# Graph attention edges: operands of the long vector instructions move from SBUF to PSUM

## The chip, the cores and the metric

One core of one Trainium2 chip runs the whole program in one launch. The metric is the device time of one execution in microseconds (us); of several runs of a kernel the median is given. The core has five engines that run side by side: TensorE (PE; its weight loads are PEld), VectorE (DVE), ScalarE (ACT), GpSimd (POOL) and SyncE (SP). A gather through a list of row numbers is issued by GpSimd, which spends its own time on each.

## The reference

A graph network on 6250 nodes with 256 features and 106250 edges (sorted by destination, self loops included), followed by a block of sliced attention. The change lies in the two graph attention layers, whose core is:

```python
feat = (h @ W.T).reshape(-1, H, HID)            # H = 4 heads, HID = 64
el = jnp.einsum('nhd,hd->nh', feat, attn_l)
er = jnp.einsum('nhd,hd->nh', feat, attn_r)
e = jax.nn.leaky_relu(el[src] + er[dst], NEG_SLOPE)
m = jax.ops.segment_max(e, dst, num_segments=N)
ex = jnp.exp(e - m[dst])
den = jax.ops.segment_sum(ex, dst, num_segments=N)
a = ex / jnp.maximum(den[dst], 1e-09)
out = jax.ops.segment_sum(a[:, :, None] * feat[src], dst, num_segments=N)
```

All of it is float32 here. Ahead of the layers stands an encoder (embedding, two dense layers, a layer norm), and behind them the sliced attention and the output product; the change touches neither.

## The kernel before

`edges` runs once for each layer. The edges, padded to 106496, are cut into 832 tiles of 128 edges, 26 batches of 32 tiles, and the batches alternate between two sets of buffers. A tile's edges lie on the 128 partitions.

**GpSimd** (L791 to L806) gathers, for each tile, the 128 rows of its source nodes (264 floats each: the features and the two attention terms) from a table in device memory into `rows`, one indirect DMA for each tile (L803), 32 in a batch. The row numbers stand in SBUF, in `idx_now`. For the batch after next it overwrites tiles that VectorE has to have scaled first: at every fourth tile it waits for `scaled_ready`.

**VectorE** (L808 to L1028) does two things, interleaved. For each pair of tiles of the present batch it makes `window` (L941: a one-hot matrix, the row 0..127 in `iota` compared with each edge's position `rel`), multiplies the gathered features by the edge weights `wt` into `scaled` (L945), and mends one column of the sums of each tile (`fix`, L955, two instructions a tile). Between these stand the steps of `prep`, the softmax of the next batch: a matrix of 128 x 128 (tile and head on the partitions, edges along the row), on which it adds `er` (L832), applies the leaky maximum (L836), scans for the running maximum forth and back (L841, L846), subtracts (L872, L877), scans the sums (L881, L886), inverts (L924) and gives the weights (L928). Where in a batch each step stands is written out by hand in the dictionary at L934; `index` (L813) copies the row numbers for the batch after next.

**TensorE** multiplies each tile's `scaled` by its `window` into a ring of four PSUM banks `p_part` (L1138), and in `prep` turns matrices: the attention terms into `p_e` (L1089) and the weights into `p_w` (L1118).

**ScalarE** copies the ring into the accumulator (L1065), picks the attention terms of the next batch once all 32 gathers have landed (`el`, L1037), takes the exponentials (L1043), and copies the turned weights from `p_w` to `wt` (L1047) and the fade factors (L1051) into SBUF.

So a batch closes on itself: gathers of a batch landed, `el`, the turn into `p_e`, L832, the rest of `prep`, scaling of that batch; and the scaling frees the buffers for gathers two batches on.

Of the kernel before, what the change touches and what calls it, by code (L numbers as in the profile page):

```python
# [5 lines left out]
ALU = mybir.AluOpType  # L6
# [8 lines left out]
P = 128  # L15
# [6 lines left out]
TPB = 32  # L22
# [654 lines left out]
def edges(c, layer):  # L677
# [8 lines left out]
    with ExitStack() as ctx:  # L686
# [17 lines left out]
        e0 = sb("e0", [BP, P])  # L704
        e = sb("e", [BP, P])
        run_max = sb("run_max", [BP, P])
        node_max = sb("node_max", [BP, P])
        full_max = sb("full_max", [BP, P])
        down = sb("down", [BP, P])
        prob = sb("prob", [BP, P])  # L710
        run_sum = sb("run_sum", [BP, P])
        node_sum = sb("node_sum", [BP, P])
        full_sum = sb("full_sum", [BP, P])
        inverse = sb("inverse", [BP, P])
# [12 lines left out]
        fade_t = sb("fade_t", [BP, TPB])  # L727
        wt = two("wt", [P, BP])
        fades = two("fades", [P, 2, TPB])
# [37 lines left out]
        with nc.Block() as block:  # L767
# [41 lines left out]
            def _(dve):  # L809
# [5 lines left out]
                def prep(b, q):  # L815
# [14 lines left out]
                    def add():  # L830
                        dve.wait_ge(prep_by_pe, by_pe(b, "eT"))
                        V.tensor_tensor(e0[:], p_e[0:BP, 0:P], er[q][:], ALU.add).then_inc(prep_by_dve, 1)  # L832

                    def leak():
                        after("e0")
                        V.scalar_tensor_tensor(out=e[:], in0=e0[:], scalar=SLOPE, in1=e0[:], op0=ALU.mult,  # L836
                                               op1=ALU.max).then_inc(prep_by_dve, 1)

                    def forth():
                        after("leak")  # L840
                        V.tensor_tensor_scan(run_max[:], cut[:, 0:P], e[:], -BIG, ALU.add,  # L841
                                             ALU.max).then_inc(prep_by_dve, 1)
# [27 lines left out]
                    def full():  # L870
                        after("carry")
                        V.scalar_tensor_tensor(out=full_max[:], in0=fst[:], scalar=carry[:], in1=node_max[:],  # L872
                                               op0=ALU.add, op1=ALU.max).then_inc(prep_by_dve, 1)

                    def shift():
                        after("full_max")
                        V.tensor_tensor(down[:], e[:], full_max[:], ALU.subtract).then_inc(prep_by_dve, 1)  # L877

                    def sum_forth():
                        dve.wait_ge(prep_by_act, by_act(b, "prob"))  # L880
                        V.tensor_tensor_scan(run_sum[:], same[:, 0:P], prob[:], 0.0, ALU.mult,  # L881
                                             ALU.add).then_inc(prep_by_dve, 1)
# [6 lines left out]
                    def ends_():  # L889
                        V.tensor_scalar(ends[:, 0, :], c.is_tile[:], run_sum[:, P - 1:P], None, ALU.mult)  # L890
                        V.tensor_scalar(ends[:, 1, :], c.is_tile[:], alpha[:], None, ALU.mult).then_inc(prep_by_dve, 1)
# [21 lines left out]
                    def sum_full():  # L913
                        after("carry_sum")
                        V.scalar_tensor_tensor(out=full_sum[:], in0=in_first[:], scalar=carry_sum[:], in1=node_sum[:],
                                               op0=ALU.mult, op1=ALU.add).then_inc(prep_by_dve, 1)

                    def guard():
                        after("full_sum")
                        V.tensor_scalar(full_sum[:], full_sum[:], 1e-9, None, ALU.max).then_inc(prep_by_dve, 1)  # L920

                    def invert():
                        after("guard")
                        V.reciprocal(inverse[:], full_sum[:]).then_inc(prep_by_dve, 1)  # L924

                    def weigh():
                        after("inverse")
                        V.tensor_tensor(weight[:], prob[:], inverse[:], ALU.mult).then_inc(prep_by_dve, 1)  # L928

# [34 lines left out]
                def batch(b, q, ahead, more=False):  # L964
# [4 lines left out]
                    for p in range(DUOS):  # L969
                        k = b * DUOS + p  # L970
                        old = 2 * k - 2
                        if p == 0:
                            if not known_below(b, 1):
                                at = bases(old, 2)
                        elif p % 4 == 1:
                            at = bases(old, 8 if p + 4 <= DUOS else 2 * (DUOS - p))
                        to = (q, p + 1) if p + 1 < DUOS else (1 - q, 0)
                        of = (q, 2 * p - 2) if p > 0 else (1 - q, TPB - 2)
                        scales = ahead or p + 1 < DUOS
                        fixes = p > 0 or not known_below(b, 1)  # L980
                        u = 2 * ((p - 1) % 4) if p > 0 else 0
                        if scales:
                            make_window(k + 1, *to)
# [28 lines left out]
                dve.wait_ge(cleared, 3 if layer == 1 else 2)  # L1012
# [6 lines left out]
                make_window(0, 0, 0)  # L1019
                dve.wait_ge(prep_by_act, by_act(0, "fades"))  # L1020
# [10 lines left out]
            def _(act):  # L1031
                A = nc.scalar.activation

                def prep(b, q):
# [5 lines left out]
                    def probs():  # L1040
                        act.wait_ge(prep_by_dve, by_dve(b, "down"))
                        A(alpha[:], full_max[:, 0:1], ACT.Exp, bias=carry[:], scale=-1.0)
                        A(prob[:], down[:], ACT.Exp).then_inc(prep_by_act, 1)  # L1043

                    def copy_weights():
                        act.wait_ge(prep_by_pe, by_pe(b, "turn"))
                        A(wt[q][:], p_w[:, 0:BP], ACT.Copy).then_inc(prep_by_act, 1)  # L1047

                    def copy_fades():
                        act.wait_ge(prep_by_pe, by_pe(b, "fades"))  # L1050
                        A(fades[q][:].rearrange("p a t -> p (a t)"), p_fade[:, 0:2 * TPB],  # L1051
                          ACT.Copy).then_inc(prep_by_act, 1)
                    return {3: pick, 15: probs, 28: copy_weights, 29: copy_fades}

# [16 lines left out]
                act.sem_inc(copied, RING)  # L1071
                act.wait_ge(cleared, 2)
                for _, step in sorted(prep(0, 0).items()):
# [8 lines left out]
            def _(pe):  # L1082
                M, T = nc.tensor.matmul, nc.tensor.transpose

                def prep(b, q):
                    def eT():
                        pe.wait_ge(prep_by_act, by_act(b, "el"))
                        pe.nop(nofuse=True)
                        T(p_e[0:BP, 0:P], el[:], c.ident[:]).then_inc(prep_by_pe, 1)  # L1089

# [759 lines left out]
```

## Time and profile before

| | us |
|---|---|
| median of 3 runs | 3407.27 |
| lowest and highest run | 3405.19, 3411.24 |
| the profiled execution, its own time | 3405.21 |
| span from its first to its last instruction | 3403.4 |

| engine | busy us | share of the span |
|---|---|---|
| TensorE | 2137.2 | 63% |
| VectorE | 2167.2 | 64% |
| GpSimd | 2039.8 | 60% |
| TensorE weight loads | 1683.4 | 49% |
| ScalarE | 1056.1 | 31% |

These shares are means over stages that have different limits. The encoder fills the first 540 us, the edges of layer 1 stand from 540 to 1728, the node features for layer 2 are made up to 1800, the edges of layer 2 stand from 1803 to 2988, and the rest closes the program. Each stage has to be read by itself: which engine has no idle time there that another engine ends.

### The profile page before, as it was taken

Reading aid. Unit: us, or ns where it says so; the run is one execution under the profiler, and the core shown is the slowest. Engines: PE = TensorE matmul, PEld = TensorE weight load, DVE = VectorE, ACT = ScalarE, POOL = GpSimd, SP = SyncE. Lnnn points to the kernel's source line nnn. Section 1 sums busy time; section 2 is a strip of 40 time slices with the busy share of each in tenths; the row PEclk is TensorE's granted clock in tenths of the full one; section 3 lists DMA queues with packets and bytes.
Section 4 is the critical chain, followed back from the end, with each engine's and each line's share of the span. In section 5 each row is a group of like instructions: output and inputs, shape, how many; then the busy total and the mean of one; then the engine's idle time right before and its main releaser. Section 6 shows DMA issues by size and latency. Waiting matters only on the chain. (4 is left out here: it accounts for less than half of the span.)

```text
span 3403.4 us, 60889 instructions
## 1 busy us (share of the span) xinstructions
PE 2137.2 (63%) x10978; PEld 1683.4 (49%) x10978; DVE 2167.2 (64%) x8245; ACT 1056.1 (31%) x2779; POOL 2039.8 (60%) x1977
## 2 busy tenths in 40 slices
PE   3899991455555555565580455565555555659979
PEld 2566661344444444554460344554444445526658
DVE  2677773566666766666652566666666666867742
ACT  0455551222333333332330222233322333323313
POOL 0122225777777777777447777777777777304523
PEclk7899996687888888777895777777778888859979
DMA  6111113333333333333224333333333333152002
GB/s 119 38 45 45 45 43 116 103 102 102 101 101 103 104 104 101 104 105 104 69 77 129 101 102 102 104 104 106 103 103 103 103 104 103 50 162 65 0 15 74
DMA packets 178782, 303.20 MB, mean 89 GB/s; under 512 B 55647, under 2 KB 121441, under 8 KB 178066
## 3 DMA queue, kind: packets, MB, share of 16 engines
q0 software_dynamic: 84864, 228.80, 25.1%
q1 hardware_dynamic: 92434, 72.56, 7.4%
q14 instruction: 184, 1.51, 0.1%
q8 instruction: 20, 0.33, 0.0%
q10 hardware_dynamic: 1280, 0.01, 0.0%
HBM read 268.12 MB, written 33.08 MB: 89 GB/s over the span
## 5 line engine op out<-in xcount | busy, mean ns | idle before, releaser
L803 POOL DMA_INDIRECT rows<-table,idx_now x1664 | 1752.3, 1053 | 507.2 <-issue 476.1
L1138 PE MATMUL p_part<-window,scaled 128*128 128x128 f32 x6656 | 1186.7, 328 | 435.5 <-DVE scaled L945 328.8
L1138 PEld LDWEIGHTS p_part<-window,scaled 128*128 128x128 f32 x6656 | 1004.3, 228 | 576.7 <-ACT acc L1065 293.4
L1065 ACT ACTIVATE acc<-p_part 128x254 f32 x1664 | 638.5, 384 | 1057.1 <-PE p_part L1138 981.1
L945 DVE TENSOR_TENSOR scaled<-rows,wt 128x512 f32<-128x512 f32 x832 | 564.4, 678 | 24.0 <-ACT fades L1051 23.9
L955 DVE SCALAR_TENSOR_TENSOR acc<-acc,fades,p_part 128x1 f32 x3328 | 555.1, 206 | 14.1 <-issue 10.6
L1089 PE MATMUL p_e<-ident,el 128*128 128x128 f32 x52 | 23.2, 447 | 635.5 <-ACT el L1037 635.5
L832 DVE TENSOR_TENSOR e<-p_e,er_now 128x128 f32<-128x128 f32 x52 | 15.2, 292 | 588.0 <-PE p_e L1089 588.0
L941 DVE TENSOR_TENSOR window<-iota,rel 128x256 f32<-128x256 f32 x832 | 343.4, 413 | 48.5 <-issue 32.9
L1089 PEld LDWEIGHTS p_e<-ident,el 128*128 128x128 f32 x52 | 9.5, 182 | 647.2 <-issue 647.2
L463 POOL DMA_INDIRECT er_start<-fe,start_i x49 | 49.4, 1008 | 307.8 <-DVE fe L548 307.8
L1037 ACT ACTIVATE el<-rows 128x128 f32<-128x128 f32 x52 | 16.1, 309 | 681.8 <-DMA rows<-table,idx_now 681.8
L1436 POOL TENSOR_TENSOR low<-logit,top 128x512 f32<-128x512 f32 x49 | 51.2, 1044 | 228.4 <-DVE top L1400 228.4
L637 PE MATMUL p_z<-w1a,xnT 128*128 128x512 f32 x392 | 186.8, 599 | 0.5 <-ACT xnT L583 0.5
L654 PE MATMUL p_fe<-fused,yT 128*128 128x264 f32 x784 | 182.6, 386 | 2.6 <-ACT yT L598 2.6
L598 ACT ACTIVATE yT<-p_zT,ln_b,ln_g 128x128 f32<-128x128 f32 x392 | 147.8, 467 | 52.1 <-PE p_zT L646 52.1
L654 PEld LDWEIGHTS p_fe<-fused,yT 128*128 128x128 f32 x784 | 145.1, 190 | 25.4 <-ACT yT L598 2.8
L455 POOL DMA_INDIRECT rows<-in_dst,tile_i x49 | 47.3, 964 | 118.5 <-DVE tile_i L499 104.5
L637 PEld LDWEIGHTS p_z<-w1a,xnT 128*128 128x128 f32 x392 | 71.4, 192 | 66.8 <-issue 64.5
L1511 PE MATMUL p_sum<-sxn,sw 128*128 128x257 f32 (+1 forms) x392 | 93.3, 381 | 1.9 <-POOL sw L1440 1.9
L1194 POOL DMA_INDIRECT er_start<-fe,start x49 | 48.3, 985 | 77.0 <-DVE fe L1208 64.8
L1702 POOL TENSOR_TENSOR xb<-x,b_out 128x256 f32<-128x256 f32 x49 | 35.6, 728 | 98.1 <-DVE y L1734 49.9
(237 smaller groups left out, 2532.8 us busy)
## 6 DMA issues: line engine op xcount, KB each, us to landing
rows<-table,idx_now POOLq DMA_INDIRECT x1664
table<-fe SPq DMA_DIRECT2D x98, 132.0 KB, 1.8
x_rows<-jx SPq DMA_DIRECT2D x49, 128.0 KB, 2.3
x<-x_rows SPq DMA_DIRECT2D x49, 128.0 KB, 2.1
x<-in_x SPq DMA_DIRECT2D x48, 128.0 KB, 2.1
jx<-in_x SPq DMA_DIRECT2D x48, 128.0 KB, 2.5
out<-y SPq DMA_DIRECT2D x48, 128.0 KB, 1.7
dst_i<-in_dst_seq SPq DMA_DIRECT2D x52, 65.0 KB, 3.0
```

The source lines that it names most:

```text
L463: nc.gpsimd.indirect_dma_start(out=d["er_start1"], out_offset=bass.IndirectOffsetOnAxis(ap=start_i[q][0:n, :], axis=0), in_=fe[q][0:n, D + ...
L598: a = A(yT[q][:, k * P:(k + 1) * P], p_zT[:, h, i * P:(i + 1) * P], ACT.Relu, bias=c.ln_b[:, k:k + 1], scale=c.ln_g[:, k:k + 1])
L637: M(p_z[q][:, h, :], xnT[q][:, k * P:(k + 1) * P], c.w1a[:, k, cols], start=k == 0, stop=False)
L654: m = M(p_fe[:, 0:ROW], yT[q][:, k * P:(k + 1) * P], c.fused[:, k, :], start=k == 0, stop=k == 7)
L803: nc.gpsimd.indirect_dma_start(out=rows[q][:, s, :], out_offset=None, in_=d[f"table{layer}"], in_offset=bass.IndirectOffsetOnAxis(ap=idx_n ...
L941: V.tensor_tensor(window[:, slot(q, p)], c.iota[:].unsqueeze(1).broadcast_to([P, 2, P]), c.rel[:, bass.ds(2 * k, 2)].unsqueeze(2).broadcas ...
L945: V.tensor_tensor(scaled[:, slot(q, p)].rearrange("p u (h f) -> p u h f", h=HEADS), rows[q][:, 2 * p:2 * p + 2, 0:D].rearrange("p u (h f) ...
L955: o = V.scalar_tensor_tensor(out=col, in0=col, scalar=fades[q][:, a, s:s + 1], in1=p_part[s % RING][:, a * P:a * P + 1], op0=ALU.mult, op1 ...
L1065: A(c.acc[:, :, bass.ds(at[s % 8] + 1, P - 1)], p_part[s % RING][:, 0:2 * P].rearrange("p (a n) -> p a n", a=2)[:, :, 1:P], ACT.Copy).then ...
L1138: m = M(p_part[s % RING][:, a * P:(a + 1) * P], scaled[:, at, s % 2, a * P:(a + 1) * P], window[:, at, s % 2, :], start=True, stop=True)
L1436: nc.gpsimd.tensor_tensor(low[q][:], logit[q][:], wide(top[q][:]), ALU.subtract).then_inc(low_ready, 1)
L1511: M(p_sum[s][:, 0:D + 1], sw[q][0:n, s * P:(s + 1) * P], xn[r][0:n, :], start=first, stop=last)
```

## The change

In `edges`, for both layers:

- the weights are no longer copied from PSUM to SBUF. There are two banks `p_w`, one for each buffer set; TensorE turns the weights into one of them, and `scale` reads them there (ScalarE's copy L1047 is gone, 52 of them in the program);
- a copy of the row 0..127 stands in each `p_w` bank too, put there by VectorE ahead of the first batch (two copies a layer), and `make_window` reads it there, from the bank of the present batch;
- the softmax matrices `e`, `run_max`, `node_max`, `prob`, `run_sum`, `node_sum`, `full_sum` lie in the four quarters of the bank `p_e`, where three of them take the place of an earlier one;
- two small products by a per-partition scalar (`last_max` and the first half of `ends`) become products with a broadcast column, since their column is now in PSUM;
- the fade factors are written to a free part of the bank `p_carry`.

Nothing is moved in the order of any engine, beyond what is added and dropped. Core of the diff:

```diff
-        e = sb("e", [BP, P])
-        run_max = sb("run_max", [BP, P])
-        node_max = sb("node_max", [BP, P])
...
-        wt = two("wt", [P, BP])
...
-        p_w = ctx.enter_context(nc.psum_tensor(f"p_w_{layer}", [P, 512], F32))
-        p_fade = ctx.enter_context(nc.psum_tensor(f"p_fade_{layer}", [P, 512], F32))
+        p_w = [ctx.enter_context(nc.psum_tensor(f"p_w{i}_{layer}", [P, 512], F32)) for i in range(2)]
+
+        turned_e, e, run_max, node_max = (p_e[0:BP, i * P:(i + 1) * P] for i in range(4))
+        run_sum, full_sum, prob, node_sum = turned_e, e, run_max, node_max
+        p_fade = p_carry[:, 320:320 + 2 * TPB]
+        wt = [p[:, 0:BP] for p in p_w]
+        iota = [p[:, 256:256 + P] for p in p_w]
...
-        ACT_PREP = ["el", "prob", "wt", "fades"]
+        ACT_PREP = ["el", "prob", "fades"]
...
-                        V.tensor_scalar(last_max[:], c.is_tile[:], node_max[:, P - 1:P], None,
+                        V.tensor_tensor(last_max[:], c.is_tile[:], node_max[:, P - 1:P].broadcast_to([BP, TPB]),
                                         ALU.mult).then_inc(prep_by_dve, 1)
...
-                def make_window(k, q, p):
+                def make_window(k, q, p, by):
                     dve.wait_ge(mm_done, 2 * k + 2)
-                    V.tensor_tensor(window[:, slot(q, p)], c.iota[:].unsqueeze(1).broadcast_to([P, 2, P]),
+                    V.tensor_tensor(window[:, slot(q, p)], iota[by].unsqueeze(1).broadcast_to([P, 2, P]),
                                     c.rel[:, bass.ds(2 * k, 2)].unsqueeze(2).broadcast_to([P, 2, P]), ALU.is_equal)
...
+                for i in range(2):
+                    V.tensor_copy(iota[i], c.iota[:]).then_inc(cleared, 1)
...
-                    def copy_weights():
-                        act.wait_ge(prep_by_pe, by_pe(b, "turn"))
-                        A(wt[q][:], p_w[:, 0:BP], ACT.Copy).then_inc(prep_by_act, 1)
...
-                        T(p_w[:, 0:BP], weight[:], c.ident[:]).then_inc(prep_by_pe, 1)
+                        T(wt[q], weight[:], c.ident[:]).then_inc(prep_by_pe, 1)
```

VectorE's order in a batch, where a step of `prep` (here the leaky maximum and the first scan) stands among the pairs. Before (the rows L955 without a tile are waits):

```order
L832 TENSOR_TENSOR e_1<-p_e,er_now_1 128x128
L945 TENSOR_TENSOR scaled<-rows_1,wt_1 128x512
L955 ISA
L955 SCALAR_TENSOR_TENSOR acc<-acc,fades_1,p_part_1 128x1
L955 ISA
L955 SCALAR_TENSOR_TENSOR acc<-acc,fades_1,p_part_1 128x1
L836 SCALAR_TENSOR_TENSOR e<-e_1 128x128
L941 TENSOR_TENSOR window<-iota,rel 128x256
```

The same place now:

```order
L829 TENSOR_TENSOR e_1<-p_e,er_now_1 128x128
L942 TENSOR_TENSOR scaled<-rows_1,p_w_1 128x512
L952 ISA
L952 SCALAR_TENSOR_TENSOR acc<-acc,fades_1,p_part_1 128x1
L952 ISA
L952 SCALAR_TENSOR_TENSOR acc<-acc,fades_1,p_part_1 128x1
L833 SCALAR_TENSOR_TENSOR p_e<-e_1 128x128
L938 TENSOR_TENSOR window<-p_w_1,rel 128x256
```

The rows stand in the same order; `wt` and `iota` have become `p_w`, and `e` is written to `p_e`.

## Rows read from the trace of the kernel before

**Rows 1.** Costliest groups of the page: count; busy us, mean ns; idle before, releaser.

```profile
L803 POOL DMA_INDIRECT rows<-table,idx_now x1664 | 1752.3, 1053 | 507.2 <-issue 476.1
...
L945 DVE TENSOR_TENSOR scaled<-rows,wt 128x512 f32<-128x512 f32 x832 | 564.4, 678 | 24.0 <-ACT fades L1051 23.9
L955 DVE SCALAR_TENSOR_TENSOR acc<-acc,fades,p_part 128x1 f32 x3328 | 555.1, 206 | 14.1 <-issue 10.6
...
L941 DVE TENSOR_TENSOR window<-iota,rel 128x256 f32<-128x256 f32 x832 | 343.4, 413 | 48.5 <-issue 32.9
```

**Rows 2.** Gathers of each layer, L803 alone, by stretch: us, POOL busy, PEclk, DMA share, GB/s.

```profile
540.70:1671.60 1130.90, 877.38 (x832) 0.78 0.39 106
1805.00:2933.30 1128.30, 874.88 (x832) 0.78 0.39 106
```

**Rows 3.** The gathers as instructions of `rows`: ns min/median/max.

```profile
L803 POOL DMA_INDIRECT rows<-table,idx_now x1664: 942/949/2134, 540.8 to 2932.3; - x185
```

**Rows 4.** Timeline at the start of layer 1: start us, us, instruction, [idle before].

```profile
546.18 7.48 DVE L1005 TENSOR_TENSOR_SCAN rows<-not_start,first_row,rows 128x832 f32<-128x832 f32 x4 [7.17 <-DMA rows<-er_start]
547.08 1.81 POOL L803 DMA_INDIRECT rows<-table,idx_now  x1 [0.30 <-issue]
...
549.19 1.54 POOL L803 DMA_INDIRECT rows<-table,idx_now  x1 [0.30 <-issue]
...
556.27 10.72 DVE L1009 MEMSET acc<- 128x12800 f32 x1 [2.62 <-issue]
...
557.22 0.95 POOL L803 DMA_INDIRECT rows<-table,idx_now  x1 [0.30 <-issue]
```

**Rows 5.** Timeline inside a batch of layer 1.

```profile
901.60 1.60 POOL L803 DMA_INDIRECT rows<-table,idx_now  x1 [0.30 <-issue]
901.69 0.68 DVE L945 TENSOR_TENSOR scaled<-rows,wt 128x512 f32<-128x512 f32 x1
```

**Rows 6.** Timeline where a batch's gathers have landed and VectorE resumes.

```profile
889.04 0.95 POOL L803 DMA_INDIRECT rows<-table,idx_now  x1 [0.30 <-issue]
...
891.47 0.29 DVE L832 TENSOR_TENSOR e<-p_e,er_now 128x128 f32<-128x128 f32 x1 [7.56 <-PE p_e L1089]
891.55 0.95 POOL L803 DMA_INDIRECT rows<-table,idx_now  x1 [0.30 <-issue]
891.68 0.68 DVE L945 TENSOR_TENSOR scaled<-rows,wt 128x512 f32<-128x512 f32 x1
```

**Rows 7.** Timeline around a reciprocal of the softmax.

```profile
956.56 0.95 POOL L803 DMA_INDIRECT rows<-table,idx_now  x1 [0.30 <-DVE scaled L945]
956.60 0.94 DVE L924 RECIPROCAL inverse<-full_sum 128x128 f32<-128x128 f32 x1
```

**Rows 8.** Gathers L803 of two batches of layer 2, columns as in rows 2.

```profile
1848.00:1888.30 40.30, 30.47 (x32) 0.54 0.41 111
1888.30:1933.10 44.80, 35.10 (x32) 0.80 0.37 101
```

**Rows 9.** VectorE's timeline at the end of a batch's work.

```profile
922.77 0.34 DVE L955 SCALAR_TENSOR_TENSOR acc<-acc,fades,p_part 128x1 f32 x2
935.83 0.29 DVE L832 TENSOR_TENSOR e<-p_e,er_now 128x128 f32<-128x128 f32 x1 [12.72 <-PE p_e L1089]
```

**Rows 10.** VectorE's groups by line and form, columns as in rows 1.

```profile
L881 DVE TENSOR_TENSOR_SCAN run_sum<-same,prob 128x128 f32<-128x128 f32 x52 | 22.0, 423 | 1.4 <-ACT prob L1043 1.3
...
L1272 DVE TENSOR_TENSOR jx<-p_h,jx 128x256 f32<-128x256 f32 x49 | 20.5, 418 | 10.3 <-DMA jx<-in_x 9.1 <-PE p_h L1315 0.7
...
L822 DVE TENSOR_TENSOR same<-dst_i 128x129 f32<-128x129 int32 x52 | 15.1, 289 | 0.0
...
L836 DVE SCALAR_TENSOR_TENSOR e<-e 128x128 f32<-128x128 f32 x52 | 14.8, 284 | 0.1
...
L862 DVE TENSOR_TENSOR brought<-carried,go_on 4x32 f32 x44 | 7.6, 173 | 0.0
```

**Rows 11.** Behind layer 1's last gather, all engines: us; PE, PEld, DVE, ACT, POOL busy; PEclk, DMA.

```profile
1671.60:1728.30 56.70, 40.54 (x250) 34.04 (x250) 48.63 (x205) 23.98 (x66) 0.00 (x0) 0.89 0.03 5
```

More of the change, by code:

```diff
@@ L704, in edges @@
         e0 = sb("e0", [BP, P])
-        e = sb("e", [BP, P])
-        run_max = sb("run_max", [BP, P])
-        node_max = sb("node_max", [BP, P])
         full_max = sb("full_max", [BP, P])
         down = sb("down", [BP, P])
[L710 to L713, printed above, removed]
         inverse = sb("inverse", [BP, P])
@@ L831, in add @@
                         dve.wait_ge(prep_by_pe, by_pe(b, "eT"))
-                        V.tensor_tensor(e0[:], p_e[0:BP, 0:P], er[q][:], ALU.add).then_inc(prep_by_dve, 1)
+                        V.tensor_tensor(e0[:], turned_e, er[q][:], ALU.add).then_inc(prep_by_dve, 1)
                     def leak():
                         after("e0")
-                        V.scalar_tensor_tensor(out=e[:], in0=e0[:], scalar=SLOPE, in1=e0[:], op0=ALU.mult,
+                        V.scalar_tensor_tensor(out=e, in0=e0[:], scalar=SLOPE, in1=e0[:], op0=ALU.mult,
                                                op1=ALU.max).then_inc(prep_by_dve, 1)
@@ L840, in forth @@
                         after("leak")
-                        V.tensor_tensor_scan(run_max[:], cut[:, 0:P], e[:], -BIG, ALU.add,
+                        V.tensor_tensor_scan(run_max, cut[:, 0:P], e, -BIG, ALU.add,
                                              ALU.max).then_inc(prep_by_dve, 1)
@@ L871, in full @@
                         after("carry")
-                        V.scalar_tensor_tensor(out=full_max[:], in0=fst[:], scalar=carry[:], in1=node_max[:],
+                        V.scalar_tensor_tensor(out=full_max[:], in0=fst[:], scalar=carry[:], in1=node_max,
                                                op0=ALU.add, op1=ALU.max).then_inc(prep_by_dve, 1)
@@ L876, in shift @@
                         after("full_max")
-                        V.tensor_tensor(down[:], e[:], full_max[:], ALU.subtract).then_inc(prep_by_dve, 1)
+                        V.tensor_tensor(down[:], e, full_max[:], ALU.subtract).then_inc(prep_by_dve, 1)
                     def sum_forth():
                         dve.wait_ge(prep_by_act, by_act(b, "prob"))
-                        V.tensor_tensor_scan(run_sum[:], same[:, 0:P], prob[:], 0.0, ALU.mult,
+                        V.tensor_tensor_scan(run_sum, same[:, 0:P], prob, 0.0, ALU.mult,
                                              ALU.add).then_inc(prep_by_dve, 1)
@@ L889, in ends_ @@
                     def ends_():
-                        V.tensor_scalar(ends[:, 0, :], c.is_tile[:], run_sum[:, P - 1:P], None, ALU.mult)
+                        V.tensor_tensor(ends[:, 0, :], c.is_tile[:], run_sum[:, P - 1:P].broadcast_to([BP, TPB]), ALU.mult)
                         V.tensor_scalar(ends[:, 1, :], c.is_tile[:], alpha[:], None, ALU.mult).then_inc(prep_by_dve, 1)
@@ L914, in sum_full @@
                         after("carry_sum")
-                        V.scalar_tensor_tensor(out=full_sum[:], in0=in_first[:], scalar=carry_sum[:], in1=node_sum[:],
+                        V.scalar_tensor_tensor(out=full_sum, in0=in_first[:], scalar=carry_sum[:], in1=node_sum,
                                                op0=ALU.mult, op1=ALU.add).then_inc(prep_by_dve, 1)
@@ L919, in guard @@
                         after("full_sum")
-                        V.tensor_scalar(full_sum[:], full_sum[:], 1e-9, None, ALU.max).then_inc(prep_by_dve, 1)
+                        V.tensor_scalar(full_sum, full_sum, 1e-9, None, ALU.max).then_inc(prep_by_dve, 1)
                     def invert():
                         after("guard")
-                        V.reciprocal(inverse[:], full_sum[:]).then_inc(prep_by_dve, 1)
+                        V.reciprocal(inverse[:], full_sum).then_inc(prep_by_dve, 1)
                     def weigh():
                         after("inverse")
-                        V.tensor_tensor(weight[:], prob[:], inverse[:], ALU.mult).then_inc(prep_by_dve, 1)
+                        V.tensor_tensor(weight[:], prob, inverse[:], ALU.mult).then_inc(prep_by_dve, 1)
                     def fade():
@@ L982, in batch @@
                         if scales:
-                            make_window(k + 1, *to)
+                            make_window(k + 1, *to, q)
                         if fixes:
@@ L1009, in _ @@
                     V.memset(c.acc[:], 0.0).then_inc(cleared, 1)
+                for i in range(2):
+                    V.tensor_copy(iota[i], c.iota[:]).then_inc(cleared, 1)
                 V.memset(sums[:, 0:1], 0.0).then_inc(cleared, 1)
                 V.memset(carried[:, 0:1], -BIG).then_inc(cleared, 1)
-                dve.wait_ge(cleared, 3 if layer == 1 else 2)
+                dve.wait_ge(cleared, 5 if layer == 1 else 4)
                 dve.sem_inc(fixed, RING)
@@ L1018, in _ @@
                         step()
-                make_window(0, 0, 0)
+                make_window(0, 0, 0, 1)
                 dve.wait_ge(prep_by_act, by_act(0, "fades"))
@@ L1042, in probs @@
                         A(alpha[:], full_max[:, 0:1], ACT.Exp, bias=carry[:], scale=-1.0)
-                        A(prob[:], down[:], ACT.Exp).then_inc(prep_by_act, 1)
-                    def copy_weights():
-                        act.wait_ge(prep_by_pe, by_pe(b, "turn"))
-                        A(wt[q][:], p_w[:, 0:BP], ACT.Copy).then_inc(prep_by_act, 1)
+                        A(prob, down[:], ACT.Exp).then_inc(prep_by_act, 1)
                     def copy_fades():
                         act.wait_ge(prep_by_pe, by_pe(b, "fades"))
-                        A(fades[q][:].rearrange("p a t -> p (a t)"), p_fade[:, 0:2 * TPB],
+                        A(fades[q][:].rearrange("p a t -> p (a t)"), p_fade,
                           ACT.Copy).then_inc(prep_by_act, 1)
-                    return {3: pick, 15: probs, 28: copy_weights, 29: copy_fades}
+                    return {3: pick, 15: probs, 29: copy_fades}
                 def batch(b, q, ahead):
@@ L1071, in _ @@
                 act.sem_inc(copied, RING)
-                act.wait_ge(cleared, 2)
+                act.wait_ge(cleared, 5 if layer == 1 else 4)
                 for _, step in sorted(prep(0, 0).items()):
@@ L1088, in eT @@
                         pe.nop(nofuse=True)
-                        T(p_e[0:BP, 0:P], el[:], c.ident[:]).then_inc(prep_by_pe, 1)
+                        T(turned_e, el[:], c.ident[:]).then_inc(prep_by_pe, 1)
                     def last():
```

## Prediction, made before the changed kernel was run

> **What bounds the kernel now.** I began with the groups of the page. The two edge stages are GpSimd's: 1664 gathers take 1752.3 us, and the 507.2 us of idle time before them are 0.305 us each, the same between any two, so GpSimd waits for nobody [rows 1]. The two stretches that hold nothing but these gathers are 1130.90 and 1128.30 us long [rows 2]: 2259.2 us, two thirds of the span, or 1.358 us a gather, which is 1.053 and 0.305. VectorE has slack there. From the step that follows a batch's landing (891.47) to the last fix before the next such wait (922.77 and 0.34) it works 31.6 us, then stands idle for 12.7 us until the next landing [rows 6, 9]. A batch of 32 gathers takes 32 x 1.358 = 43.4 us, so GpSimd sets the period.
>
> The question is what a gather's 1.053 us consist of. The median is 949 ns and the shortest 942 [rows 3]; the mean is 104 ns above the median. Half of the gathers take the same time and some are stretched, in all by 1752.3 - 1664 x 0.949 = 173 us. What stretches them is read off the timeline. At the start of layer 1 VectorE runs four scans of 1.85 us each, of two SBUF operands; the gather that starts within the first takes 1.81 us and the next 1.54, with two more of 1.54 behind them [rows 4]. It fits a single hold: some 0.09 us after its start the gather has to wait until the scan that is running ends, then needs 0.86 us more. (547.17 to the end of the first scan near 548.03 is 0.86; 0.09 + 0.86 + 0.86 = 1.81.) Inside a batch the same: a gather starts at 901.60, `scaled` at 901.69; 901.69 + 0.68 + 0.86 ends at 903.2, and the gather ends at 903.20 [rows 5].
>
> What doesn't stretch them matters as much. A memset of 10.72 us that only writes SBUF left the gather at 557.22 at 0.95 us [rows 4]. A reciprocal of 0.94 us with one SBUF input, begun 0.04 us after the gather, left it at 0.95 [rows 7]. And L832, which reads one operand in PSUM and one in SBUF, ran from 891.47 to 891.76, over the point 891.64 at which the gather of 891.55 would be held: it took 0.95 [rows 6]. So the hold comes from a vector instruction with two SBUF operands, and goes when one of them is in PSUM.
>
> **The change part by part.** If a held gather waits for the rest of an instruction of length D, and gathers come every T = 1.358 us at no fixed phase, n such instructions cost n x D x D / (2T). For `scaled`: 832 x 0.678 x 0.678 / 2.716 = 141 us; for `window`: 832 x 0.413 x 0.413 / 2.716 = 52 us [rows 1]; for the four scans of a batch, each as L881: 208 x 0.423 x 0.423 / 2.716 = 13.7; for six steps of 128 elements, each as L836 at 0.284: 312 x 0.0807 / 2.716 = 9.3 [rows 10]. Together 216, against 168 measured (173 less some 5 us of the scans at the start of the layers, which come below). The formula gives too much, as the last moments of an instruction hold nothing; I scale it by 168/216 = 0.78.
>
> *Leaves:* `scaled` about 110 us, `window` 41, the scans 11, four of the six steps 5: all of them read one operand in PSUM now.
>
> *Stays:* three instructions with two SBUF operands, `same` (L822), `leak` (L836, which reads `e0` twice) and `brought` (L862) [rows 10]: 52 x (0.289² + 0.284² + 0.173²) / (2 x 1.254) x 0.78 = 3 us; with each of them always in the way for its whole length 52 x 0.746 = 39 us, my upper bound. And the scans at the start of a layer (L1005), which the change leaves: 0.86 + 3 x 0.59 = 2.6 us a layer [rows 4], 5.3 for both.
>
> So 173 - 3 - 5 = 165 us go, and a gather takes 0.954 us on average. Nothing else stands in a gather's way: its start needs tiles scaled by VectorE, and at the tightest place, the fifth gather of a batch, begun at 889.04 + 4 x 1.254 = 894.06, the pair it overwrites is scaled by 891.68 + 0.68 = 892.36, 1.7 us earlier [rows 6]. That the memory keeps up is shown by the second batch of layer 2: its gathers run without a stretch, 30.47 us for 32, in 40.3 us, at 111 GB/s and a DMA share of 0.41, not far above the 101 and 0.37 of the batch behind it [rows 8].
>
> *VectorE's new prices.* A PSUM operand costs little: L1272 on 256 elements, one operand in PSUM, takes 418 ns, `window` with both in SBUF 413; L832 on 128 takes 292, L836 with SBUF alone 284 [rows 1, 6, 10]. That is 5 to 8 ns. No row shows VectorE writing a matrix to PSUM, nor reading PSUM through a broadcast; nearest are these, and below them a gain of some 20 ns, since `scaled` may itself have been held by a gather. Inside the period this costs nothing: 31.6 us of work stand under 32 x 1.254 = 40.1 us of gathers, so 45 instructions may each grow by 190 ns before VectorE is late. It shows only behind the last gather, where POOL has nothing and VectorE is busy 48.63 of 56.70 us [rows 11]; there some 67 of its instructions in each layer change: 67 x 2 x 8 ns = 1 us lost.
>
> The Trainium skill ("VectorE: DVE Perf Modes", the section on the TRN2 errata) gives a float32 instruction 58 cycles plus its elements from SBUF, and 120 plus its elements from PSUM, at 0.96 GHz: 65 ns more for each. The trace differs, 5 to 8 ns as above; by that price the sum would lose 8 us more behind the last gathers, as an estimate from the page.
>
> *ScalarE's copy* of the weights goes (52 of them), and with it one of two results that the first `scaled` of a batch waited for; the other, the fade factors, comes later anyhow, so I count nothing. It would be worth at most its own length on a path that has 8 us of slack. The two copies of `iota` a layer run while gathers run: nothing.
>
> **Sum.** 3405.2 us, the profiled execution's own time, less 165 plus 1: 3241. The median lies 2 us above that execution: 3243 us for the median, 4.8% less.
>
> **The rivals.** *The hold doesn't come from two operands, and stays.* The Trainium skill ("SBUF — State Buffer", "Who interferes with whom") says that a vector instruction with two SBUF inputs contends with a GpSimd instruction that reads SBUF and not with one that only writes it, and infers that making a gather's descriptors needs the write side, which copies and products by a scalar in their fast mode take and a `tensor_tensor` doesn't. By that inference the long instructions were innocent, and the change would give nothing. As a mechanism of this kernel: the holds come from the copies and scalar products near by (L813, L821, L827, L828, which the change leaves as they are), and the time remains at 3407. Against it stand the scans of rows 4 and the arithmetic of rows 5. The page's first half agrees with the trace if a gather reads its row numbers from SBUF, as this one does.
>
> *Only the first operand counts.* `window` keeps `rel`, its second operand, in SBUF and has its first in PSUM. If it is the second alone that holds, its 41 us stay: 3284. Against it is L832, built the same way [rows 6].
>
> *VectorE becomes the bound, slower than before.* Between two elements `scaled` and `window` differ by (678 - 413) / 256 = 1.04 ns [rows 1]. If a broadcast read of PSUM went at half that pace, `scaled` would grow by 0.53 us and `window` by 0.27, 12.8 us over the 16 pairs of a batch, and the matrices of `prep` some 1.5: 31.6 + 14.3 = 45.9 us, above the 43.4 of now. It decides from 43.4 - 31.6 = 11.8 us a batch. The price is 50 batches x 2.5 = 125 us, and some 25 us behind each layer's last gather, where two batches are finished by VectorE alone: 3407 + 175 = 3580. For it speaks only that no row shows such a read.
>
> *The three that stay line up with the gathers*, 39 us in place of 3: 3279. VectorE's steps and the gathers both follow the landing of a batch, so phases can lock.
>
> **How the numbers follow.** Forecast 3243: 0.82. Lined up, or only the first operand (near 3280): 0.09. Nothing gained (3407): 0.04. VectorE the bound: 0.05. The low end: all of the 173 us, and gathers at the shortest 942 ns instead of 949, 12 us more: 3407 - 173 - 5 = 3229, where I take less than half of the 12. The high end is the case lined up, 3280. Faster by over 0.2% (about what a measurement of this kernel tells from none) 0.91, within it 0.04, slower 0.05.
>
> **What would show it.** The mean of L803 should fall from 1053 to about 954 ns with the median at 949, its idle time stay near 0.305 us each, and each layer's stretch of gathers shrink from 1130 to 1048 us. `scaled` and `window` should stay within 10 ns or so of 678 and 413, or fall. VectorE's idle time at L832 should shrink from some 12 to 9 us a batch. The stretch behind the last gather should stay at 56 us. I am wrong if gathers still last 1.5 us beside `scaled`, if GpSimd's idle time is ended by `scaled`, or if VectorE's batch grows past 40 us.

## The result, and the profile after

The changed kernel takes 3233.12 us in the median (3230.96 to 3235.32, four runs) where the kernel before, run beside it, takes 3409.14 (3405.19 to 3411.24): a ratio of 0.9485, with a 95% interval from 0.9469 to 0.9501. The forecast was 3243 with a range from 3229 to 3280.

The profiled execution after has 3233.4 us of its own time, 171.8 less than that of before (3405.21). The groups of the page after, with the columns of [rows 1] (line numbers have shifted: L803 is now L800, L945 L942, L941 L938, L832 L829):

```profile
L800 POOL DMA_INDIRECT rows<-table,idx_now x1664 | 1580.6, 950 | 506.8 <-issue 469.7
...
L942 DVE TENSOR_TENSOR scaled<-rows,p_w 128x512 f32<-128x512 f32 x832 | 562.1, 676 | 23.2 <-ACT fades L1046 23.1
L952 DVE SCALAR_TENSOR_TENSOR acc<-acc,fades,p_part 128x1 f32 x3328 | 550.0, 205 | 6.1 <-issue 2.8
L938 DVE TENSOR_TENSOR window<-p_w,rel 128x256 f32<-128x256 f32 x832 | 342.8, 412 | 50.6 <-issue 27.8
...
L829 DVE TENSOR_TENSOR e<-p_e,er_now 128x128 f32<-128x128 f32 x52 | 15.2, 292 | 433.5 <-PE p_e L1084 433.5
```

The gathers went from 1752.3 to 1580.6 us of busy time, 171.7 less, which is the whole difference between the two profiled executions; their idle time stayed (507.2, now 506.8), so GpSimd still waits for nobody and still sets the period. VectorE's two long instructions kept their times (678 to 676 ns and 413 to 412) with one operand in PSUM. The stretches of the gathers alone, as in [rows 2], and the gathers as instructions of `rows`, as in [rows 3]:

```profile
541.00:1584.40 1043.40, 790.16 (x832) 0.81 0.42 115
1716.40:2760.00 1043.60, 790.44 (x832) 0.81 0.42 115
```

```profile
L800 POOL DMA_INDIRECT rows<-table,idx_now x1664: 942/946/1902, 541.0 to 2759.0; - x185
```

The two layers' stretches are 87.5 and 84.7 us shorter here, at 115 GB/s in place of 106. The timeline after shows both what is gone and what stayed. Inside a batch a gather starts 0.33 us after `scaled`, while it runs, and takes 0.94 us; at the start of a layer the scans still hold the gathers as in [rows 4]:

```profile
547.29 1.81 POOL L800 DMA_INDIRECT rows<-table,idx_now  x1 [0.30 <-issue]
...
549.41 1.54 POOL L800 DMA_INDIRECT rows<-table,idx_now  x1 [0.30 <-issue]
...
868.51 0.67 DVE L942 TENSOR_TENSOR scaled<-rows,p_w 128x512 f32<-128x512 f32 x1
...
868.84 0.94 POOL L800 DMA_INDIRECT rows<-table,idx_now  x1 [0.30 <-issue]
```

This is no single case. Counted over the two traces, 207 gathers of the kernel before begin 0.06 to 0.48 us after a `scaled` has begun, and each lasts at least 72 ns longer than the median gather, 0.28 us in the mean. In the changed kernel 254 gathers begin so, and none lasts over 4 ns longer than the median.

Behind the last gather, all engines, as in [rows 11]:

```profile
1584.40:1639.70 55.30, 38.30 (x250) 31.88 (x250) 48.33 (x204) 23.69 (x64) 0.00 (x0) 0.93 0.03 5
```

VectorE's 48.63 us of before are 48.33 here, so the PSUM operands cost nothing where VectorE is the bound.

### The profile page after: what moved, and what is told of

Read it like the earlier page. It is cut to its first block and busy times, and to the rows that moved or that the text cites. A ratio compares the mean times of both kernels' runs of the same rounds, so it can differ in the third digit from the quotient of the medians.

```text
span 3231.6 us, 60793 instructions
## 1 busy us (share of the span) xinstructions
PE 2107.5 (65%) x10978; PEld 1653.9 (51%) x10978; DVE 2153.9 (67%) x8249; ACT 1045.7 (32%) x2727; POOL 1867.5 (58%) x1977
## 5 line engine op out<-in xcount | busy, mean ns | idle before, releaser
L800 POOL DMA_INDIRECT rows<-table,idx_now x1664 | 1580.6, 950 | 506.8 <-issue 469.7
L1133 PE MATMUL p_part<-window,scaled 128*128 128x128 f32 x6656 | 1159.1, 322 | 450.4 <-DVE scaled L942 333.8
L1133 PEld LDWEIGHTS p_part<-window,scaled 128*128 128x128 f32 x6656 | 977.4, 222 | 590.6 <-ACT acc L1060 302.5
L942 DVE TENSOR_TENSOR scaled<-rows,p_w 128x512 f32<-128x512 f32 x832 | 562.1, 676 | 23.2 <-ACT fades L1046 23.1
L938 DVE TENSOR_TENSOR window<-p_w,rel 128x256 f32<-128x256 f32 x832 | 342.8, 412 | 50.6 <-issue 27.8
L829 DVE TENSOR_TENSOR e<-p_e,er_now 128x128 f32<-128x128 f32 x52 | 15.2, 292 | 433.5 <-PE p_e L1084 433.5
L1498 PE MATMUL bank<-wc,sxnT 128*128 128x512 f32 x196 | 93.7, 602 | 0.0
```

The source lines that it names most:

```text
L800: nc.gpsimd.indirect_dma_start(out=rows[q][:, s, :], out_offset=None, in_=d[f"table{layer}"], in_offset=bass.IndirectOffsetOnAxis(ap=idx_n ...
L938: V.tensor_tensor(window[:, slot(q, p)], iota[by].unsqueeze(1).broadcast_to([P, 2, P]), c.rel[:, bass.ds(2 * k, 2)].unsqueeze(2).broadcast ...
L942: V.tensor_tensor(scaled[:, slot(q, p)].rearrange("p u (h f) -> p u h f", h=HEADS), rows[q][:, 2 * p:2 * p + 2, 0:D].rearrange("p u (h f) ...
L1133: m = M(p_part[s % RING][:, a * P:(a + 1) * P], scaled[:, at, s % 2, a * P:(a + 1) * P], window[:, at, s % 2, :], start=True, stop=True)
L1498: m = M(p_l[q][:], xnT[q][:, k, :], c.wc[:, k, :], start=k == 0, stop=k == 1)
```

## The experiments

Two theories stood against each other. Mine: a vector instruction with two operands in SBUF holds a gather that GpSimd starts meanwhile. The rival: copies and products by a scalar do it, and instructions on two tensors don't. That is the inference of the Trainium skill ("SBUF — State Buffer", "Who interferes with whom").

### One part of the change at a time

Three kernels keep one part each and put the other two back into SBUF. The edits, on the changed kernel (`e1` has the first and third, `e2` the second and third, `e3` the first two):

```diff
-                    V.tensor_tensor(window[:, slot(q, p)], iota[by].unsqueeze(1).broadcast_to([P, 2, P]),
+                    V.tensor_tensor(window[:, slot(q, p)], c.iota[:].unsqueeze(1).broadcast_to([P, 2, P]),
...
-        wt = [p[:, 0:BP] for p in p_w]
+        wt = two("wt", [P, BP])
+        turned_w = [p[:, 0:BP] for p in p_w]
...
+                    def copy_weights():
+                        act.wait_ge(prep_by_pe, by_pe(b, "turn"))
+                        A(wt[q][:], turned_w[q], ACT.Copy).then_inc(prep_by_act, 1)
...
-        turned_e, e, run_max, node_max = (p_e[0:BP, i * P:(i + 1) * P] for i in range(4))
-        run_sum, full_sum, prob, node_sum = turned_e, e, run_max, node_max
+        turned_e = p_e[0:BP, 0:P]
+        e, run_max, node_max, run_sum, full_sum, prob, node_sum = (
+            sb(n, [BP, P])[:] for n in ("e", "run_max", "node_max", "run_sum", "full_sum", "prob", "node_sum"))
```

> Of the change only the edge weights stay in PSUM, read by scaled; the 0..127 row and the softmax matrices are back in SBUF. Theory (a vector instruction with two SBUF operands holds a gather until it ends): of the 173 us of stretch scaled's share goes, 110 us by the scaled formula, so about 3299 us and a mean gather of 0.985 us. If the instruction running at the moment of the hold is counted instead, scaled's share is nearer to 127 us: 3282. Rival (copies and products by a scalar hold the gathers, two operands don't): no change, 3409.

> Of the change only the 0..127 row stays in PSUM, read by window, whose other operand is in SBUF; the weights are copied to SBUF again and the softmax matrices are in SBUF. Theory: window's share goes, 41 us by the formula (28 by the count): 3368 to 3381 us, mean gather 1.03 us. Rival (only the second operand of an instruction holds, and window's second is in SBUF either way; or no two-operand hold at all): 3409.

> Of the change only the softmax matrices stay in PSUM; weights and the 0..127 row are in SBUF. Theory: the scans and four steps of 128 elements stop holding, 15 us: 3394 us, mean gather 1.044 us. Rival: 3409. If the three parts sum to the whole change (176 us of 3409), holds by one instruction don't shield those by another; a sum below it means that a hold taken away is in part taken over by the next instruction in the row.

The medians on one chip, beside 3403.57 us of the kernel before: `e1` 3278.88 (ratio 0.9635, interval 0.9618 to 0.9652), `e2` 3367.85 (0.9897, 0.9881 to 0.9914), `e3` 3373.66 (0.9914, 0.9897 to 0.9930). So the weights alone give 125 us, the row 0..127 alone 36, the softmax alone 30. The gathers of each, by the groups of GpSimd:

```profile
L801 POOL DMA_INDIRECT rows<-table,idx_now x1664 | 1624.8, 976 | 506.9 <-issue 463.3 <-DVE scaled L943 42.9 <-DVE idx_now L811 0.6
```

```profile
L802 POOL DMA_INDIRECT rows<-table,idx_now x1664 | 1713.4, 1030 | 506.9 <-issue 487.4 <-DVE scaled L944 15.8 <-DVE idx_now L812 3.7
```

```profile
L801 POOL DMA_INDIRECT rows<-table,idx_now x1664 | 1723.3, 1036 | 506.9 <-issue 469.1 <-DVE scaled L943 33.5 <-DVE idx_now L811 4.3
```

(`e1`, `e2`, `e3`, in this order.) Every part gains, so the rival that expected 3409 three times falls. So does the rival by which only an instruction's second operand counts, as `window` gains in `e2` with its second operand still in SBUF; `scaled` keeps its first operand there in `e1`.

The sizes differ from those that the formula gave: 110, 41 and 16 us were forecast. The second forecasts put down ahead of `e1` and `e2`, 127 and 28 us from a count of the instruction running at the moment of the hold, are close for `scaled` and no nearer for `window`. And the three sum to 190 us where the whole change gives 176; in the gathers' busy time, against the second profile of the kernel before further down, to 178 us where the whole gives 166.

The traces show whose holds went. A held gather is taken here as one that lasts more than 24 ns over the median. In the kernel before there are 603, and 600 of them end within 15 ns of 0.82 us after the recorded end of one vector instruction (0.75 us after a scan's). By this sign each hold belongs to an instruction; none of those assigned belongs to one that reads PSUM, in any of these traces. Holds in us, and the number of gathers:

```
                            before        e1            e2            e3            changed
scaled                      127 (368)       0           128 (416)     101 (300)       0
window                       31 (145)      40 (209)       0            41 (182)       0
softmax matrices              9  (69)       5  (45)       6  (81)       0             0
scans at a layer's start      6   (8)       6   (8)       5   (8)       6   (8)       5   (8)
others and unassigned         2  (13)       1   (5)       1   (8)       2  (10)       2  (29)
all                         174 (603)      52 (267)     140 (513)     150 (500)       7  (37)
```

The softmax matrices held gathers for 9 us and not for 30. What `e3` gains beyond that it gains elsewhere: `scaled`, which is the same instruction there, holds for 101 us in place of 127, and `window` for 41 in place of 31. A second profile of the kernel before has 129, 26 and 10 us in the first three rows, so these shifts are larger than what two executions of one kernel differ by. So a part's gain isn't its own holds alone, and the parts aren't additive: with one hold gone, the gathers begin at other moments of VectorE's steps, and as the counts say, fewer fall into `scaled` and more into `window`.

### The same added instruction, with its operand in SBUF and in PSUM

Two kernels add one more instruction of 256 elements behind each `window` of the changed kernel; nobody reads its result. One operand is `ident` in SBUF, the other the row 0..127, from SBUF in `d1` and from PSUM in `d2`:

```diff
                             make_window(k + 1, *to, q)
+                            V.tensor_tensor(extra[:], c.iota[:].unsqueeze(1).broadcast_to([P, 2, P]),
+                                            c.ident[:].unsqueeze(1).broadcast_to([P, 2, P]), ALU.add)
```

> The changed kernel, and behind each window one more vector instruction of the same size (256 elements, about 0.41 us) with both operands in SBUF, whose result nobody reads. Theory: the formula gives 832 x 0.413 x 0.413 / (2 x 1.255) x 0.78 = 44 us more of gathers (mean 0.976 us), and some 20 us behind the last gathers, where VectorE is the bound: about 3297 us. Rival (two operands don't hold): the 20 us alone, 3253, mean gather 0.950.

> The same added instruction with its first operand in PSUM. Theory: no hold, mean gather 0.950 us, only the 20 us behind the last gathers: about 3253 us. Rival (VectorE's load as such stretches the gathers, or where the operand lies doesn't matter): as with both in SBUF, 3297.

The gathers and the added instruction of `d1`, then of `d2`:

```profile
L801 POOL DMA_INDIRECT rows<-table,idx_now x1664 | 1601.1, 962 | 512.5 <-issue 465.8 <-DVE scaled L943 41.2 <-DVE idx_now L811 5.5
...
L982 DVE TENSOR_TENSOR extra<-iota,ident 128x256 f32<-128x256 f32 x830 | 341.8, 412 | 0.0
```

```profile
L801 POOL DMA_INDIRECT rows<-table,idx_now x1664 | 1580.9, 950 | 524.6 <-issue 466.7 <-DVE scaled L943 50.0 <-DVE idx_now L811 7.9
...
L982 DVE TENSOR_TENSOR extra<-p_w,ident 128x256 f32<-128x256 f32 x830 | 340.4, 410 | 0.0
```

The added instructions last equally long, 412 and 410 ns; the gathers are held for 20 us more by the one and for nothing by the other. By the sign above, 105 gathers are held by the added instruction in `d1` and none in `d2`. This shows that the operand's place decides, not VectorE's load. The amount was missed: 20 us, not 44. The formula lets gathers begin at every moment alike; in `d1`, by the table at the end, 59 begin between 0.16 and 0.20 us before an added instruction, and 6 to 17 in intervals of the same width while it runs. In time the two stand at 3276.62 (ratio 0.9643, 0.9623 to 0.9662) and 3264.31 (0.9594, 0.9576 to 0.9613), `d2` 11 us above what I expected, and there the row shows why: GpSimd's idle time has grown by 18 us, from 506.8 to 524.6. It now waits for `scaled`: 17 of the 19 gathers that start late are the first of a batch. The timeline of `d2` at two consecutive landings, and at such a first gather:

```profile
867.73 0.29 DVE L830 TENSOR_TENSOR e<-p_e,er_now 128x128 f32<-128x128 f32 x1 [0.52 <-PE p_e L1087]
...
907.42 0.29 DVE L830 TENSOR_TENSOR e<-p_e,er_now 128x128 f32<-128x128 f32 x1 [3.66 <-PE p_e L1087]
```

```profile
944.25 0.68 DVE L943 TENSOR_TENSOR scaled<-rows,p_w 128x512 f32<-128x512 f32 x1
...
945.71 0.94 POOL L801 DMA_INDIRECT rows<-table,idx_now  x1 [1.12 <-DVE scaled L943]
```

VectorE's idle time ahead of a landing is down to 0.52 and 3.66 us in turn: with one more instruction a pair it is nearly the bound. The changed kernel itself, between the same two steps of consecutive batches:

```profile
866.34 0.29 DVE L829 TENSOR_TENSOR e<-p_e,er_now 128x128 f32<-128x128 f32 x1 [5.29 <-PE p_e L1084]
...
906.33 0.29 DVE L829 TENSOR_TENSOR e<-p_e,er_now 128x128 f32<-128x128 f32 x1 [8.80 <-PE p_e L1084]
```

### A copy, out of SBUF and out of PSUM

The rival's own instruction, in the same place:

```diff
                             make_window(k + 1, *to, q)
+                            V.tensor_copy(extra[:].rearrange("p a n -> p (a n)"), c.wc_bias[:, 0:2 * P])
```

and in `d4` the row 0..127 of the PSUM bank instead, read twice. So `d4` differs from `d3` in the operand's place and also in how it is read: 128 elements repeated, not 256 in a row.

> The same place, but a copy of 256 float32 elements from SBUF to SBUF, one operand. Theory (two SBUF operands hold): no hold, mean gather 0.950 us, and some 10 us behind the last gathers: about 3243 us. Rival (a copy in its fast mode takes both sides of what VectorE and GpSimd share): at some 0.28 us each, 832 x 0.28 x 0.28 / (2 x 1.255) x 0.78 = 20 us more, mean gather 0.962, about 3263 us.

> The changed kernel and behind each window a copy of 256 float32 elements, as in d3, but out of PSUM. In d3 the copies out of SBUF held 114 gathers for 6.6 us in all. If a copy holds a gather because its operand in SBUF is read in a way that takes what GpSimd needs, this one holds none, and the mean gather is 0.950 us with 0.954 in d3. If a copy holds by its write to SBUF, the holds are as in d3 or longer. Behind the last gathers VectorE is later by the copies, as in d3 or some us more, since a copy out of PSUM may be slower.

The gathers and the copies of `d3`, then of `d4`:

```profile
L801 POOL DMA_INDIRECT rows<-table,idx_now x1664 | 1587.8, 954 | 507.2 <-issue 466.3 <-DVE scaled L943 36.6 <-DVE idx_now L811 4.3
...
L982 DVE COPY extra<-wc_bias 128x256 f32<-128x256 f32 x830 | 244.3, 294 | 0.0
```

```profile
L801 POOL DMA_INDIRECT rows<-table,idx_now x1664 | 1579.5, 949 | 526.1 <-issue 467.9 <-DVE scaled L943 50.6 <-DVE idx_now L811 7.6
...
L982 DVE COPY extra<-p_w 128x256 f32<-128x256 f32 x830 | 342.2, 412 | 0.0
```

The copy out of SBUF holds gathers too: 7.2 us more than in the changed kernel (1587.8 against 1580.6). Out of PSUM it holds none (1579.5), though it lasts 412 ns instead of 294 and writes the same tile. By the sign above, 70 gathers of `d3` are held by the added copy, for 6.9 us, and none of `d4`. So my theory was too narrow: one SBUF operand is enough where the copy runs at the shorter time. The rival's 20 us were too many. A write of this tile doesn't hold by itself, as `d4` makes the same one; whether in the shorter copy it is the read or the faster write that holds isn't shown here. The changed kernel itself has holds of this kind: 16 of its 37 held gathers end 0.82 us after a product by a scalar with one SBUF operand, `fst` (L824) or `cut` (L825), for 1.3 us. The medians are 3251.94 us (ratio 0.9567, 0.9550 to 0.9583) and 3265.70 (0.9596, 0.9577 to 0.9615). `d4` is the slower one although its gathers are free: its copies are longer, so VectorE is late, and GpSimd idles 526.1 us.

### The scans at the start of a layer

`f1` aims at the last large holds. The multiplier of the scans at the start of a layer is copied into two of the four banks of partial products, which stand unused then, and each scan is cut in two:

```diff
+                V.tensor_copy(p_part[0][:, 0:512], c.not_start[:, 0:512])
+                V.tensor_copy(p_part[1][:, 0:W], c.not_start[:, 512:EPP]).then_inc(halved, 1)
...
-                    V.tensor_tensor_scan(spread[:, h, :], c.not_start[:], er_at[:, :, h],
+                    V.tensor_tensor_scan(spread[:, h, 0:512], p_part[0][:, 0:512], er_at[:, 0:512, h],
...
+                    V.tensor_tensor_scan(spread[:, h, 512:EPP], p_part[1][:, 0:W], er_at[:, 512:EPP, h],
+                                         spread[:, h, 511:512],
```

> The changed kernel, with the four long scans at the start of each layer (about 1.85 us each) reading their first operand from the partial-product banks, which nothing uses by then; each scan is cut in two pieces, as one bank holds 512 columns. Theory: the eight gathers that these scans held, 5.3 us in all, run free: no gather over 1.2 us, mean 0.947 us instead of 0.950, and the time 5 us below the changed kernel on the same chip. Rival (the changed kernel's last holds come from the length of an instruction, not its operands): the gathers at the start stay at 1.5 us and the time is the same.

> The changed kernel itself, for comparison on the same chip: 0.9485 of the kernel before, as in its first runs.

The gathers of `f1` as instructions and as a group:

```profile
L801 POOL DMA_INDIRECT rows<-table,idx_now x1664: 942/946/1082, 543.4 to 2757.9; - x185
```

```profile
L801 POOL DMA_INDIRECT rows<-table,idx_now x1664 | 1575.2, 947 | 506.9 <-issue 468.8 <-DVE scaled L943 30.8 <-DVE idx_now L811 7.3
```

The longest gather is 1082 ns where it was 1902, and their busy time is 5.4 us below 1580.6 (1580.7 in the changed kernel's profile on this chip): the 5.3 that were forecast. The pieces of a scan still last about 1.26 and 0.88 us, longer than `scaled`, so length alone holds nothing. The median is 3228.05 us (3225.68 to 3232.68, five runs; 0.9486 of the kernel before, 0.9473 to 0.9499) beside 3236.25 us of the changed kernel on the same chip (3232.26 to 3237.03, five runs; 0.9507, 0.9495 to 0.9520). That is 8 us, though the two intervals overlap; 5 of the 8 are the gathers, and 3 lie within the scatter of the runs.

### The kernel before, once more

> The kernel before once more, for its profile on this chip. Its median gather was 949 ns, that of the changed kernel and of six kernels built from it 946 or 947. If the 3 ns belong to the program, they are here again; if to that one execution or chip, the median is 946 here and the whole change of the gathers is that of the held ones.

One run, 3397.87 us. Its gathers, as instructions and as a group:

```profile
L803 POOL DMA_INDIRECT rows<-table,idx_now x1664: 942/946/1727, 541.0 to 2924.3; - x185
```

```profile
L803 POOL DMA_INDIRECT rows<-table,idx_now x1664 | 1746.6, 1050 | 506.9 <-issue 471.3 <-DVE scaled L945 31.7 <-DVE idx_now L813 4.0
```

The 949 ns of [rows 3] belonged to that one execution or its chip, not to the program: the median is 946 here too. Of the 171.7 us between the two profiled executions, 1664 x 3 ns = 5 us are of this kind, and 166 remain for the change: this row's 1746.6 less 1580.6.

## Why the prediction held, and where its steps missed

**The bound: right.** GpSimd's gathers set both edge stages before and after, with the same 0.305 us between them, and the gain is their shorter time alone.

**What stretches a gather: right in the main, with two faults.** `d1` and `d2` show that an operand's place decides, and 172 of the 174 us of holds in the kernel before end with an instruction that reads SBUF twice. But "a hold comes from a vector instruction with two SBUF operands" was too narrow: `d3` shows that a copy out of SBUF holds as well. And there is no single point 0.09 us after a gather's start. As the table below shows, an instruction that starts up to 0.04 us after the gather held nothing in `d1`, while `scaled` in the kernel before held 38 of 39 gathers from there. So the reciprocal of [rows 7], which began 0.04 us after its gather, was no sure evidence; L832 of [rows 6], begun 0.08 us before, was. The scans of [rows 4] last 1.93 to 1.95 us on record, not the 1.85 of the prediction, which is about how far apart they start; the first ends at 548.13, and its gather 0.76 us later, not 0.86.

**The total: right.** 165 us were forecast from the gathers, and 166 remain once the 3 ns of one execution are taken off. This is no luck of the wrong shares below: the total was the measured 173 us less what stays, whatever the shares. Of what stays, the size was right and the parts weren't. Of the 3 us put on `same`, `leak` and `brought` the first held 0.7 and the others next to nothing, while `fst` and `cut`, for which no hold was counted, held 1.3; the scans held 5.4 as forecast. The median came 10 us under the forecast: 5 us are the 3 ns of that one execution, about 2 the other gathers' time, 1 the price of PSUM that VectorE didn't pay, and 2 that the median stood at the profiled execution's time and not above it.

**The shares: missed.** `scaled` gave 125 us alone in place of 110, `window` 36 in place of 41, the softmax 30 in place of 16; by the holds in the trace of the kernel before they had 127, 31 and 9. The step that failed is the formula, with gathers "at no fixed phase" and one factor, 0.78, for all lengths. The phase isn't free: in that trace 41 gathers begin 0.12 to 0.14 us ahead of a `scaled`, and none 0.06 to 0.08. And the last 0.12 us or so of an instruction hold nothing, which takes little from 0.678 us and a great deal from 0.413 or less. How much of the miss each of the two makes isn't shown.

**VectorE's prices: too dear, in the safe direction.** 5 to 8 ns more were forecast, and the long two came out 1 to 2 ns shorter; 55.3 us behind the last gather where 56.7 stood. The Trainium skill's 65 ns more for a PSUM source ("VectorE: DVE Perf Modes", on the TRN2 errata) don't show here: 412 ns against 413. The rival in which a broadcast read of PSUM goes at half pace is out by the same rows.

**VectorE's slack: missed.** "45 instructions may each grow by 190 ns" came from one batch of 31.6 us and the wait of 12.72 us behind it. Batches alternate: the idle time ahead of L829 is 5.29 and 8.80 us in two neighbours, so one of the two kinds has some 3.5 us less slack than the other. The wait of 7.56 us in [rows 6] was already of the tighter kind. Mean idle time there, 433.5 / 52 = 8.3 us, looks like the 9 that were forecast, but it is raised by four waits of 17 to 25 us at the start of the layers, and the tighter batch decides: `d2` and `d4`, with one instruction more a pair, already made GpSimd wait for 18 and 19 us. The wait came at the first gather of a batch, not at the fifth, which the prediction had taken as the tightest place.

**The rivals.** That copies and products by a scalar alone make the holds is out by `d1`, and that in an instruction on two tensors the first or the second alone makes them, by `e1` and `e2`. The three instructions that stay didn't line up with the gathers: they held 0.8 us of the 39. The rule from the Trainium skill ("SBUF — State Buffer", "Who interferes with whom") split in two. Its first half, that two SBUF inputs contend with a GpSimd instruction that reads SBUF, agrees with the 20 us of `d1`, as these gathers read their row numbers there; its list of copies agrees with the 7 us of `d3`. Its inference, that a two-tensor instruction doesn't stall the making of descriptors, doesn't hold for these gathers.

## What to carry to other kernels

Where an engine without a single wait sets the period, compare the mean of its instruction with the median: a gap between them can be time that another engine takes from it, as here, and the timeline shows which instructions run beside the long ones. Here a PSUM operand in VectorE's long instructions freed GpSimd's gathers at no price to VectorE (a copy is another matter: 412 ns out of PSUM in `d4`, 294 out of SBUF in `d3`), and what was left could be found by looking at the longest gather again. Before VectorE is given more work in such a place, read its slack from two neighbouring batches, not from one.

## What was not expected of the hardware

How long a gather is held depends on when the vector instruction begins. In `d1` and `d2` I took, from the traces, each gather whose nearest added instruction began in one of these intervals around the gather's own start, and averaged the gather's duration less 946 ns. The last columns are the same for `scaled` in the kernel before, less its 949 ns:

```
instruction starts,           added, two SBUF (d1)    added, one PSUM (d2)    scaled (before)
ns after the gather's start   gathers  held, ns       gathers  held, ns       gathers  held, ns
-240 to -200                      7       74              20       0              22      306
-160 to -120                     17      140              10       0               2      432
 -80 to  -40                      6      224              17      -1              58      490
   0 to   40                     27        0              38       0              39      553
  80 to  120                     28      136              34       0              20      432
 160 to  200                     59        0              15       0              18       40
```

An instruction under way holds the gather until some 0.12 us before its own recorded end: one of `d1` that began 0.06 us before has 0.35 us left of 412 ns, and held 0.22. Where it begins near the gather's start it is the whole hold or none, and the border isn't the same everywhere. In `d1` none of the 27 that begin in the first 0.04 us after holds; of `scaled` in the kernel before, 38 of 39 do. Between 0.08 and 0.12 us the added instruction holds 10 of 28 gathers for its whole length, `scaled` 14 of 20. What tells these apart isn't shown by any run here.
